# Experts' rows added up in memory by accumulating scatters, in place of one stored row per pair

**Profiler page.** One profiled execution on the slowest core, in us unless ns is written; L12 is line 12 of the kernel. 1 busy time (PEld: TensorE's weight loads), 2 busy tenths in 40 slices (PEclk: granted clock), 3 DMA queues, 4 the chain that ended last, 5 costly groups with the idle time before them and its releaser, 6 DMA issues.

```text
span 377.9 us, 11213 instructions
## 1 busy us (share of the span) xinstructions
PE 251.9 (67%) x4734; PEld 198.7 (53%) x4734; DVE 215.9 (57%) x758; ACT 105.6 (28%) x212; POOL 147.0 (39%) x149
## 2 busy tenths in 40 slices
PE   2944875764877648669357767742189999999800
PEld 1533643764644547555346555631168888888700
DVE  5587486575676583694964876664134333444326
ACT  1234512243312226113154131012023333233200
POOL 1323223322267341248360237515405555544533
PEclk9975558659556657656766665555579999999965
DMA  7980000000001000001000001000313242521054
GB/s 255 357 336 0 3 3 3 4 2 2 3 28 36 2 2 2 3 3 58 3 2 2 4 2 46 18 3 29 99 35 121 82 154 84 153 76 36 26 191 152
DMA packets 17011, 22.84 MB, mean 60 GB/s; under 512 B 2519, under 2 KB 10984, under 8 KB 16962
## 3 DMA queue, kind: packets, MB, share of 16 engines
q1 hardware_dynamic: 14626, 17.90, 14.5%
q0 software_dynamic: 2336, 4.24, 3.5%
HBM read 11.56 MB, written 11.10 MB: 60 GB/s over the span
## 4 chain that ended last, share of the span: by engine, by line
PE 41%; DVE 27%; issue 14%; ACT 9%; DMA 4%; POOL 3%; SPq 0%; POOLq 0%; DVEq 0%; ACTq 0%
PE ps L1621 9%; PE ps L1638 6%; PE ps L1351 6%; PE ps L1336 5%; DVE arena L961 4%; PE ps L1452 3%; PE ps L1419 3%; ACT arena L773 2%; PE ps L1361 2%; PE ps L1507 2%; DMA arena<-pair_out 2%; DVE zl L924 2%; DVE arena L999 2%; DVE last_p L1278 2%; DVE arena L930 2%
## 5 line engine op out<-in xcount | busy, mean ns | idle before, releaser
L694 POOL DMA_INDIRECT pair_out<-arena,meta x40 | 38.9, 972 | 51.5 <-DVE arena L1269 36.7
L876 ACT ACTIVATE arena<-ps 128x385 f32<-128x385 f32 (+1 forms) x64 | 27.6, 438 | 67.4 <-PE ps L1621 66.6
L1336 PE MATMUL ps<-const,arena 128*128 128x128 f32 x120 | 25.3, 359 | 28.7 <-DMA arena<-dispatched 11.7
L1638 PE MATMUL ps<-w2t,arena 128*128 128x128 f32 x320 | 42.8, 281 | 1.5 <-DVE arena L1269 1.5
L1638 PEld LDWEIGHTS ps<-w2t,arena 128*128 128x128 f32 x320 | 40.0, 191 | 3.9 <-DVE arena L1269 3.0
L1621 PE MATMUL ps<-arena,w1t 128*128 128x256 f32 (+1 forms) x128 | 39.5, 453 | 1.1 <-issue 1.1
L596 POOL DMA_INDIRECT dispatched<-row,idx x32 | 31.6, 987 | 17.7 <-issue 10.1
L1336 PEld LDWEIGHTS ps<-const,arena 128*128 128x128 f32 x120 | 18.6, 181 | 31.9 <-DMA arena<-dispatched 11.8
L642 POOL TENSOR_TENSOR arena<-arena,const 128x576 f32<-128x576 f32 x16 | 20.9, 1308 | 34.3 <-DVE arena L999 34.2
L579 POOL TENSOR_TENSOR rstd<-ve,half_neg 128x4 f32<-128x4 f32 (+1 forms) x10 | 8.9, 893 | 56.9 <-DVE ve L903 56.8
L1621 PEld LDWEIGHTS ps<-arena,w1t 128*128 128x128 f32 x128 | 24.1, 199 | 11.7 <-issue 3.3
(11 more groups left out here) (176 smaller groups left out, 496.3 us busy)
## 6 DMA issues: line engine op xcount, KB each, us to landing
dispatched<-fill SPq DMA_DIRECT2D x12, 260.0 KB, 5.6
arena<-dispatched SPq DMA_DIRECT2D x8, 325.0 KB, 3.4
w1t<-in_w SPq DMA_DIRECT2D x8, 256.0 KB, 2.6
w2t<-in_w SPq DMA_DIRECT2D x8, 256.0 KB, 3.0
pair_out<-zero SPq DMA_DIRECT2D x4, 512.0 KB, 7.4
arena<-pair_out SPq DMA_DIRECT2D x4, 512.0 KB, 5.3
out<-arena SPq DMA_DIRECT2D x4, 256.0 KB, 2.3
const<-in_constants SPq DMA_DIRECT2D x1, 854.0 KB, 5.3
```

The lines of the kernel that those rows point to most:

```text
L694: pool.indirect_dma_start(pair_d, bass.IndirectOffsetOnAxis(ap=meta[:, u, a, 0:1].bitcast(U32), axis=0), orow[:, u, a, :], None, bounds_ch ...
L876: a_.activation(hid[:, u, f, c0:c0 + cn], ps[:, k % 4, 0:cn], ACT.Silu).then_inc(hid_done[u].sem, 1)
L1336: return nc.tensor.transpose(out, in_, ident[0:in_.shape[0], 0:in_.shape[0]])
L1638: m = mm(row_bank(u, a)[:, 0:P], hid[:, u, f, 1 + a * P:1 + (a + 1) * P], w2t[:, u, f, :], start=(f == 0), stop=(f == FT - 1))
```

**Starting point.**

| quantity | value |
|---|---|
| median of 3 runs | 381.69 us (379.99 to 382.06) |
| the profiled execution, its own time | 379.68 us |
| its span in the profile | 377.9 us |
| mean granted clock | 0.712 |
| busy: PE / DVE / ACT / GpSimd | 251.9 / 215.9 / 105.6 / 147.0 us |
| from 298 to 308 us (experts): PE / DVE / GpSimd busy of 10 us | 9.82 / 3.94 / 4.78 us |
| from 368 to 378 us (end): PE / DVE / GpSimd busy of 10 us | 0.00 / 6.34 / 3.43 us |
| 40 scatters to `pair_out` on GpSimd | 38.9 us busy, 0.97 us each |
| load of `pair_out`, 4 x 512 KB | 5.3 us from issue to landing (median) |

**Reference program.**

```python
k_probs, k_idx = jax.lax.top_k(probs, K)                  # K = 2
k_probs = k_probs / jnp.sum(k_probs, axis=-1, keepdims=True)
flat_e = k_idx.reshape(-1)
...
keep = rank < capacity                                     # capacity = 641
buf = jnp.zeros((E, capacity, H), x.dtype).at[flat_e, slot].add(dispatched)
h = jax.nn.silu(jnp.einsum('ech,ehf->ecf', buf, w1))
out_buf = jnp.einsum('ecf,efh->ech', h, w2)
pair_out = out_buf[flat_e, slot] * keep[:, None].astype(x.dtype)
combined = jnp.sum(pair_out.reshape(N, K, H) * k_probs[..., None], axis=1)
return combined.reshape(B, T, H) + x
...
x = x + gb * _L0_ffn_ref(h, ...)
```

**Change tried.** Pair numbers become token numbers. The scatters add their rows to `token_sums`, one row for each token, set to zero at the start. Two rows of one token come from different experts, so each expert's scatters begin when those of the expert before have landed. Empty slots point at spare rows behind the tokens, each slot at its own, and are written too. The 641st slot is made a row on TensorE, and scattered with its expert, eight indices of which seven point at spare rows. At the end one row for each token is loaded, and nothing is added in pairs.

```diff
-ROWS = 12 * 512
+ROWS = NE * CAP
+SPARE = 6 * P
+ACC = NTOK + SPARE
...
-    pair_d = nc.dram_tensor("pair_out", [PAIRS, DM], F32, kind="Internal").ap()
-    pair_v = pair_d.rearrange("(p g n) c -> g p (n c)", g=GROUPS, p=P)
+    acc_d = nc.dram_tensor("token_sums", [ACC, DM], F32, kind="Internal").ap()
+    acc_v = acc_d[0:NTOK, :].rearrange("(p g t) c -> g p (t c)", g=GROUPS, p=P)
...
-            for n in range(12):
-                sp.dma_start(disp_d[512 * n:512 * n + 512, :].rearrange("(p a) c -> p (a c)", a=4),
+            for n in range(NE):
+                sp.dma_start(disp_d[CAP * n:CAP * n + CM, :].rearrange("(p a) c -> p (a c)", a=CT),
                               fill[:].rearrange("p a c -> p (a c)")).then_inc(s_filled, 16)
-            for n in range(4):
-                sp.dma_start(pair_d[1024 * n:1024 * n + 1024, :].rearrange("(p a) c -> p (a c)", a=8), zero[:]).then_inc(s_filled, 16)
+            sp.dma_start(disp_d.rearrange("(e s) c -> e s c", s=CAP)[:, CM, :], fill[0:NE, 0, :]).then_inc(s_filled, 16)
+            for n in range(2):
+                sp.dma_start(acc_d[1024 * n:1024 * n + 1024, :].rearrange("(p a) c -> p (a c)", a=8), zero[:]).then_inc(s_filled, 16)
+            sp.dma_start(acc_d[NTOK:ACC, :].rearrange("(p a) c -> p (a c)", p=P), zero[:, 0:SPARE]).then_inc(s_filled, 16)
...
             for g in range(GROUPS):
-                sp.dma_start(yb[:, g].rearrange("p t k c -> p (t k c)"), pair_v[g]).then_inc(s_yb[g], 16)
+                sp.dma_start(yb[:, g].rearrange("p t c -> p (t c)"), acc_v[g]).then_inc(s_yb[g], 16)
...
-                    pool.indirect_dma_start(pair_d, bass.IndirectOffsetOnAxis(ap=meta[:, u, a, 0:1].bitcast(U32), axis=0),
-                                            orow[:, u, a, :], None, bounds_check=PAIRS - 1, oob_is_err=False).then_inc(osc[u].sem, 16)
...
+                    pool.indirect_dma_start(acc_d, bass.IndirectOffsetOnAxis(ap=meta[:, u, a, 0:1].bitcast(U32), axis=0),
+                                            orow[:, u, a, :], None, bounds_check=ACC - 1, oob_is_err=True,
+                                            compute_op=ALU.add).then_inc(osc[u].sem, 16)
+
+            def last_row_out(u, i):
+
+                at = i * 2 + u
+                pool.wait_ge(r_done[u].sem, r_done[u].now(i, LAST_AT + 2))
+                apart(pool)
+                pool.indirect_dma_start(acc_d, bass.IndirectOffsetOnAxis(ap=last_at[:, at:at + 1], axis=0),
+                                        lastR[:, u, :], None, bounds_check=ACC - 1, oob_is_err=True,
+                                        compute_op=ALU.add).then_inc(osc[u].sem, 16)
+
+            pool.wait_ge(s_lastA, 2)
+            for i in range(NE // 2):
+                for u in range(2):
+                    if u:
+                        pool.wait_ge(osc[0].sem, osc[0].now(i))
+                    elif i:
+                        pool.wait_ge(osc[1].sem, osc[1].now(i - 1))
+                    rows_out(u, i, 0, LAST_AT + 1)
+                    last_row_out(u, i)
+                    rows_out(u, i, LAST_AT + 1, CT)
...
-                g_.tensor_tensor(ys[:, g], yb[:, g, :, 0, :], yb[:, g, :, 1, :], ALU.add).then_inc(s_pys, 1)
-                pool.wait_ge(s_pys, n + 1)
-                g_.tensor_tensor(ys[:, g], ys[:, g], output_gate(g), ALU.mult).then_inc(s_pyg, 1)
+                g_.tensor_tensor(ys[:, g], yb[:, g], output_gate(g), ALU.mult).then_inc(s_pyg, 1)
...
+            v_.tensor_copy(fill[:, :, DM:DM + 1].bitcast(U32).rearrange("p a o -> p (a o)"), K["spare"]).then_inc(s_fillms, 1)
...
-                v_.tensor_copy(lastO[:, at:at + 1] if isinstance(i, int) else lastO[:, bass.ds(at, 1)],
-                               row_bank(u, LAST_AT)[:, P:P + 1]).then_inc(r_done[u].sem, 1)
+                v_.tensor_scalar(lastR[:, u, :], row_bank(u, LAST_AT)[0:NE, P:2 * P], lastW[:, at:at + 1], None,
+                                 ALU.mult).then_inc(r_done[u].sem, 1)
...
-            dve.wait_ge(s_lastO, 1)
-            v_.tensor_scalar(lastR[:], T4[0:NE, 0:P], lastx[:, DM + 1:RW], None, ALU.mult).then_inc(s_lastR, 2)
             rows(1, i, LAST_AT + 1, CT)
 
             for n, g in enumerate(VECTOR_OUT):
                 dve.wait_ge(s_yb[g], 16)
-                v_.tensor_tensor(ys[:, g], yb[:, g, :, 0, :], yb[:, g, :, 1, :], ALU.add).then_inc(s_ys, 1)
-                dve.wait_ge(s_ys, n + 1)
-                v_.tensor_tensor(ys[:, g], ys[:, g], output_gate(g), ALU.mult).then_inc(s_yg, 1)
+                v_.tensor_tensor(ys[:, g], yb[:, g], output_gate(g), ALU.mult).then_inc(s_yg, 1)
...
-                        m = mm(row_bank(u, a)[:, P:P + 1], last_p[:, u], ones_col[:], start=True, stop=True)
+                        m = mm(row_bank(u, a)[0:NE, P:2 * P], ones8[:], last_p[:, u], start=True, stop=True)
```

More of the change, by code:

```diff
@@ L62 @@
            ("qmask", NSUB), ("later", P), ("row32", BLK), ("hmask", HG), ("smask", SW), ("tri", P), ("spread", P), ("tile_half", TG * 2 * BPT), ("blk", BPT),
-           ("cos", GROUPS * TG * ROPE_HALF), ("sin", GROUPS * TG * ROPE_HALF), ("keep", GROUPS), ("iota", NE), ("pid", TG * TOPK)]
+           ("cos", GROUPS * TG * ROPE_HALF), ("sin", GROUPS * TG * ROPE_HALF), ("keep", GROUPS), ("iota", NE), ("pid", TG * TOPK), ("spare", CT), ("spare_last", NE)]
 COL, _at = {}, 0
@@ L107, in constants @@
     c[:, COL["iota"]] = np.arange(NE)[None, :]
-    c[:, COL["pid"]] = (PAIRS // P) * r + np.arange(TG * TOPK)[None, :]
+    c[:, COL["pid"]] = (NTOK // P) * r + np.arange(TG * TOPK)[None, :] // TOPK
+    c[:, COL["spare"]] = NTOK + CT * r + np.arange(CT)[None, :]
+    c[:, COL["spare_last"]] = np.where(r == np.arange(NE)[None, :], 0, NTOK + CM + NE * (r % NE) + np.arange(NE)[None, :])
     return c
@@ L201, in program @@
         half_neg = sb("half_neg", [P, GROUPS + 1, TG])
-        fill = sb("fill", [P, 4, RW])
+        fill = sb("fill", [P, CT, RW])
         zero = sb("zero", [P, 1024])
@@ L299, in program @@
         last_p = sb("last_p", [P, 2, DM])
-        ones_col = sb("ones_col", [P, 1])
         lastT = sb("lastT", [P, NE + 1])
-        lastO = sb("lastO", [P, NE])
-        lastR = sb("lastR", [NE, DM])
+        ones8 = sb("ones8", [P, NE])
+        lastI = sb("lastI", [NE, NE])
+        lastW = sb("lastW", [NE, NE])
+        last_at = sb("last_at", [NE, NE], U32)
+        lastR = sb("lastR", [NE, 2, DM])
         bT = carve(2, CAP)
@@ L307, in program @@
         orow = carve(2, CT, DM)
-        yb = carve(GROUPS, TG, TOPK, DM)
+        yb = carve(GROUPS, TG, DM)
         ys = carve(GROUPS, TG, DM)
@@ L439, in program @@
         r_done = [event(f"rows_done{u}", CT + 1, "dve") for u in range(2)]
-        osc = [event(f"rows_out{u}", 16 * CT) for u in range(2)]
+        osc = [event(f"rows_out{u}", 16 * (CT + 1)) for u in range(2)]
         outs_left = [event(f"outs_left{u}", 1, "sp") for u in range(2)]
-        s_lastO, s_lastR, s_lastS = sem("last_out_T"), sem("last_out_rows"), sem("last_rows_out")
+        s_lastI, s_lastA = sem("last_tables"), sem("last_rows_at")
         s_yb = [sem(f"pairs_in{g}") for g in range(GROUPS)]
-        s_ys, s_yg, s_yo = sem("pairs_sum"), sem("pairs_gated"), sem("out_ready")
-        s_pys, s_pyg, s_pyo = sem("pool_pairs_sum"), sem("pool_pairs_gated"), sem("pool_out_ready")
+        s_yg, s_yo = sem("sums_gated"), sem("out_ready")
+        s_pyg, s_pyo = sem("pool_sums_gated"), sem("pool_out_ready")
         s_out = sem("out_written")
@@ L553, in _ @@
                 sp.wait_ge(osc[u].sem, osc[u].now(NE // 2 - 1))
-            sp.wait_ge(s_lastS, 16)
             for g in range(GROUPS):
-                sp.dma_start(yb[:, g].rearrange("p t k c -> p (t k c)"), pair_v[g]).then_inc(s_yb[g], 16)
+                sp.dma_start(yb[:, g].rearrange("p t c -> p (t c)"), acc_v[g]).then_inc(s_yb[g], 16)
             for g in OUT_ORDER:
@@ L570, in _ @@
             g_.memset(ones_row[:], 1.0).then_inc(s_ms, 1)
-            g_.memset(ones_col[:], 1.0).then_inc(s_ms, 1)
+            g_.memset(ones8[:], 1.0).then_inc(s_ms, 1)
             g_.memset(ones_b[:], 1.0).then_inc(s_ms, 1)
@@ L586, in dispatch @@
             def dispatch(p):
-                pool.wait_ge(s_filled, 16 * 16)
+                pool.wait_ge(s_filled, 16 * (NE + 4))
                 pool.wait_ge(row_done.sem, row_done.now(p.step))
@@ L884, in _ @@
             dve.wait_ge(s_fillms, 2)
-            v_.memset(fill[:, :, DM:DM + 1], 1e9).then_inc(s_fillms, 1)
             v_.memset(v1[:, :, :, DH:E1], 1.0).then_inc(s_dms, 1)
@@ L1147, in dve_body @@
                     dve.wait_ge(prow_done.sem, prow_done.now(g))
-                    v_.tensor_scalar(pid[:], pid[:], float(TG * TOPK), None, ALU.add).then_inc(pid_next.sem, 1)
+                    v_.tensor_scalar(pid[:], pid[:], float(TG), None, ALU.add).then_inc(pid_next.sem, 1)
                     dve.wait_ge(pid_next.sem, pid_next.now(g))
@@ L1282, in last_out, with last_tables @@
                 at = i * 2 + u
```

(14 more changed lines are left out.)

**Estimate beforehand.** TensorE was taken to bound the last third at 10.07 us per expert, with scatters hidden behind it; savings at the end, less 0.5 us for the last landing, gave a gain of 3 to 3.5 us: 378.5 us, range 375.5 to 390.

**Outcome.** Run time went up by 6.4%.

The kernel takes 404.93 us after the change (median of 10 runs, 399.79 to 407.67), and 380.78 us before it (median of 10 runs): a ratio of 1.064, with a 95% interval of 1.056 to 1.072. The profiled execution after took 405.54 us, with a span of 403.7 us.

A forecast was written before the change was run, and what follows sets the result against it.

The forecast's parts named there:

- the price of an issue: Scatters on GpSimd: issues that follow each other start 1.27 us apart, so an expert's sixth starts at 350.74, after 349.47.
- 0.8 us of slack: Between experts' scatters: a plain sixth lands at 352.9, the next expert's begin at 353.74; additions may take 3.0 us to land.
- The strongest way to a slower kernel: Experts' scatters: additions land in about 5 us, an expert takes 11.4 us, and the time is 390 us.
- The landing of plain scatters: Scatters on GpSimd: a plain one lands 2.2 us after its issue began.
- The end: Final loads and VectorE: 1 MB for 2 MB, load's 6.22 us falls by about 3; VectorE ends near 371, against 374.9.
- a longer last landing: After the last expert's scatters: the last scatter's longer landing takes back 0.5 us of the gain at the end.
- VectorE was to start 0.8 us earlier: At the end: VectorE's remaining six operations, some 5.9 us, can start at about 365.2.
- The left-over slot's matmul: TensorE's work for each expert: the matmul for the left-over slot is of the size of the one it replaces.
- The fills: At the kernel's start: the fills lie far ahead of their first use.

**Why the prediction was wrong.**

Forecast were 378.5 us, with a range from 375.5 to 390; measured were 404.93.

**The main cause.** A scatter that adds holds GpSimd for 1.55 us, against 0.97 us for a plain one, and lands 3.3 us after its issue began, against 2.2 us. Six of them for each expert (one, of eight rows, holds it for 1.34 us), with the wait for the expert before, take GpSimd 13.24 us, more than the 10.07 us in which TensorE made an expert before. Over seven intervals that is 22.2 us of the 25.8 us by which the spans differ, and 3.7 us more come from the last expert's scatters. With the addition alone left out (a token then keeps one of its two rows), and all else as changed, the kernel took 381.35 us, 1.000 times the time before (0.995 to 1.005).

**The step that failed: the price of an issue.** The prediction saw the place, a sixth scatter and a wait between experts, and counted 0.8 us of slack; but it spaced the additions 1.27 us apart, which is the spacing of plain scatters, and let only the landing grow, to an estimate of 2.5 to 3 us with no row behind it. Measured are 1.86 us from issue to issue and a landing of 3.3 us. By these sizes the last of six issues starts 9.08 us after the first and not 6.4, and the next expert's first follows 4.20 us later, of which 3.34 are the landing and 0.86 pass on GpSimd until the first scatter starts, for which the prediction had no term. The strongest way to a slower kernel that it named, a landing of 5 us, had the mechanism half right: the landing is exposed in each interval, but it grew by 1.1 us only, and the longer issues cost more than it did (2.7 us in each interval).

**Why it took three things together.** Five additions take 5 x 1.86 = 9.3 us, which fit under TensorE's pace; the sixth scatter adds 1.65 us, and the wait 2.3 us. With a memory of its own for each set of buffers, and so no wait for the expert right before, the interval was 10.98 us and the time 384.40 us; the rows of every second expert are then missing from the output, and nothing is spent on adding the two memories up. With the sixth scatter alone left out, and its rows missing from the output, it was 11.54 us and 387.59 us. With both it was 10.36 us and 378.99 us, 1.002 times the time before (0.998 to 1.006). Over seven intervals the gains, 15.8 and 11.9 us, don't add up to the 20.1 us of both, since below TensorE's pace there is nothing left to gain. The wait itself has a reason: the Trainium skill, "DMA: Bandwidth & Descriptors", section "Rules for kernel authors", says that an accumulating transfer reads its destination and writes it later with nothing holding the bytes in between, and that one has to wait for the earlier transfer's semaphore. No run here left it out on one and the same memory.

**The landing of plain scatters was read rightly.** It was 2.2 us in the kernel before, 2.5 us with the addition alone left out of the changed kernel, and 3.3 us with it. The Trainium skill, "DMA: Bandwidth & Descriptors", section "Anatomy of one DMA — SWDGE (gpsimd) path", fits a transfer issued by GpSimd as 2.0 us and the bytes at 436 GB/s; for the 64 KB of a scatter that is an estimate of 2.15 us. The trace of the kernel before agrees for its plain scatters (2.2 us), and that of the changed kernel doesn't for those that add (3.3 us); there the measurement decides.

**The end: near in its first half.** The prediction gave the end 3 to 3.5 us, a longer last landing of 0.5 us taken off. From the issue of the final loads to VectorE's last operation it is 9.2 us and was 12.4 us, so 3.2 us came; the last landing took 1.0 us more and not 0.5. VectorE was to start 0.8 us earlier too, as half the bytes are loaded, but it started 3.5 us after the issue as before. Of the 3.2 us, 2.0 us went again behind VectorE's last operation: at the very end the trace shows a wait for TensorE's sequencer of 2.4 us, where before it was 0.4 us. In the four kernels with parts of the change left out or replaced this wait was between 0.7 and 2.4 us; what sets it wasn't followed.

**The left-over slot's matmul: wrong.** It was taken to be of the size of the one it replaces. It makes 128 columns where the old one made one, and lengthens each expert by 0.27 us on TensorE (1.37 us in place of 1.10 between the blocks around it); where TensorE set the pace (with the wait and the sixth scatter both gone), the interval was 10.36 us and not 10.07. Eight experts lose about 2 us, which hides behind GpSimd after the change, and takes the gain of the end away when GpSimd is relieved.

**The fills: right.** They were taken to lie far ahead of their first use. They are issued some 11 us later than before (from 20.9 us on in place of 9.5), and the first rows that need them go out at 108.6 us.

**What to carry to other kernels.**

Before a sum is moved into the transfers, ask for two prices of the transfer that adds, its issue and its landing, and lay the whole chain of issues of one step against the pace of the step; an engine that is half idle can be a third too slow once each of its operations costs 60% more, one is added, and a wait keeps them from overlapping. Where steps add to the same memory, the landing of the last transfer stands in every interval; two memories that take turns remove it (from 13.24 to 10.98 us here), but adding them up at the end costs a time that no run here measured. A reduction on TensorE should be costed by the columns it makes, not by the size of what it replaces.

**What the runs showed of the hardware.**

The dearer issue hardly depends on the number of rows: a scatter of 8 rows takes 1.34 us on GpSimd when it adds and 0.89 us when it doesn't, one of 128 rows 1.55 and 0.97 us. The queue of GpSimd's transfers shows the additions in its packets. Here it is from the page of the kernel after (packets, MB, share of 16 engines), and then with the addition alone left out:

```profile
q0 software_dynamic: 7040, 4.79, 8.9%
```

```profile
q0 software_dynamic: 2560, 4.79, 3.8%
```

The same bytes take 2.75 times the packets and 2.3 times the share of the engines' span. Yet this traffic held up nobody else: where the 40 additions ran without a sixth scatter and without the wait, the transfer engines were busy for 0.55 of the experts' stretch against 0.31 before, and TensorE kept the full granted clock (1.00) and a pace that its own extra matmul explains.
